# Two blocks of modulated convolutions and feed-forward layers: taps moved within SBUF, loads reordered, small work spread over the engines

**Trace summary.** How to read it: one execution, slowest core, us unless ns; L and a number is a source line. 1 busy time by engine, 2 the same in 40 slices (tenths; PEclk the granted TensorE clock), 3 DMA queues, 4 the chain that set the end, 5 groups by cost and what they waited for, 6 DMA issues and landing times.

```text
span 198.5 us, 2509 instructions; the slowest of 8 cores (192.5 to 198.5 us)
## 1 busy us (share of the span) xinstructions
PE 184.9 (93%) x972; PEld 142.0 (72%) x972; DVE 81.9 (41%) x194; ACT 52.5 (26%) x92; POOL 67.2 (34%) x62
## 2 busy tenths in 40 slices
PE   5599998669999999999999999999999999999892
PEld 5565655469877788888888888886888997744371
DVE  3476949990552334031230302421533537512314
ACT  6110446000531421432241313014000016166600
POOL 0385719910000437645716437994000000000000
PEclk9999999969999999999999999999999999999999
DMA  6299997599684999998230000000045300000005
GB/s 130 62 245 301 284 278 266 137 250 323 149 334 116 143 286 245 292 320 249 76 119 0 0 0 0 3 0 0 0 164 136 115 12 0 3 0 0 0 3 211
DMA packets 23084, 26.07 MB, mean 131 GB/s; under 512 B 1408, under 2 KB 17792, under 8 KB 22816
## 3 DMA queue, kind: packets, MB, share of 16 engines
q1 hardware_dynamic: 19648, 17.06, 31.8%
q10 hardware_dynamic: 3424, 8.85, 14.6%
HBM read 21.84 MB, written 4.06 MB: 130 GB/s over the span
## 4 chain that ended last, share of the span: by engine, by line
PE 79%; DVE 12%; DMA 3%; ACT 2%; issue 1%; DVEq 0%; ACTq 0%
PE bank L838 15%; PE bank L839 15%; PE bank L840 15%; PE bank L766 10%; PE bank L1069 3%; DMA style<-in_style 3%; PE bank L594 3%; PE bank L1105 3%; PE bank L1082 2%; ACT hid L1188 2%; PE bank L499 2%; DVE rows L743 1%; PE bank L774 1%; PE bank L1093 1%; DVE h L555 1%
## 5 line engine op out<-in xcount | busy, mean ns | idle before, releaser
L834 POOL TENSOR_TENSOR u_lo<-raw,u_hi 128x1024 fp32r<-128x1024 f32 (+1 forms) x11 | 26.5, 2406 | 57.0 <-ACT d_hi L828 57.0
L838 PE MATMUL bank<-z_hi,u_hi 128*128 128x512 f32 (+1 forms) x84 | 33.3, 396 | 0.0
L839 PE MATMUL bank<-z_lo,u_hi 128*128 128x512 f32 (+1 forms) x84 | 33.3, 396 | 0.0
L840 PE MATMUL bank<-z_hi,u_lo 128*128 128x512 f32 (+1 forms) x84 | 33.3, 396 | 0.0
L1257 DVE TENSOR_TENSOR hid<-hid,bank 128x512 f32<-128x512 f32 (+1 forms) x11 | 7.5, 686 | 58.3 <-PE bank L840 58.3
L766 PE MATMUL bank<-taps,xin 128*126 128x128 f32 (+1 forms) x192 | 24.3, 282 | 0.0
L766 PEld LDWEIGHTS bank<-taps,xin 128*126 128x126 f32 (+1 forms) x192 | 23.0, 196 | 1.3 <-issue 1.2
L840 PEld LDWEIGHTS bank<-z_hi,u_lo 128*128 128x128 f32 (+1 forms) x84 | 15.6, 186 | 4.1
L828 ACT ACTIVATE u_hi<-raw 128x1024 fp32r<-128x1024 f32 (+1 forms) x11 | 11.5, 1041 | 26.6 <-PE bank L840 14.4
L839 PEld LDWEIGHTS bank<-z_lo,u_hi 128*128 128x128 f32 (+1 forms) x84 | 15.6, 186 | 4.0
L838 PEld LDWEIGHTS bank<-z_hi,u_hi 128*128 128x128 f32 (+1 forms) x84 | 15.6, 185 | 3.9
(11 more groups left out here) (149 smaller groups left out, 256.7 us busy)
## 6 DMA issues: line engine op xcount, KB each, us to landing
taps<-kernel_rows SPq DMA_DIRECT2D x8, 768.0 KB, 12.1
raw<-in_gu ACTq DMA_DIRECT2D x10, 512.0 KB, 6.3
raw<-in_dn ACTq DMA_DIRECT2D x10, 256.0 KB, 7.1
bd<-in_bd SPq DMA_DIRECT2D x2, 768.0 KB, 11.4
kernel_rows<-h SPq DMA_DIRECT2D x4, 384.0 KB, 5.0
res<-in_xr SPq DMA_DIRECT2D x1, 1024.0 KB, 9.4
xin<-in_xc SPq DMA_DIRECT2D x1, 1024.0 KB, 13.4
x_rows<-res SPq DMA_DIRECT2D x4, 256.0 KB, 2.2
```

What stands on the lines that cost most here:

```text
L834: last = G.tensor_tensor(low, src, high.bitcast(F32), ALU.subtract)
L838: MM(dst, a_hi, b_hi, start=first, stop=False)
L839: MM(dst, a_hi, b_lo, start=False, stop=False)
L840: return MM(dst, a_lo, b_hi, start=False, stop=final)
```

**Starting point.**

- time, median of 3 runs: 200.24 us (199.68 to 200.62)
- the profiled execution: its time / span of its slowest core: 200.41 us / 198.5 us
- spans of the 8 cores: 192.5 to 198.5 us
- granted TensorE clock, by core: 0.966 to 0.999
- PE, PE weight load busy: 184.9 us (93%), 142.0 us (72%)
- DVE, ACT, POOL busy: 81.9, 52.5, 67.2 us
- DMA: 26.07 MB, mean 131 GB/s
- chain of waits by engine: PE 79%, DVE 12%, DMA 3%, ACT 2%

**Task.**

```
for block in (L0, L1):
    for typ in ('same', 'upsample', 'same', 'downsample'):      # per sample, 32 -> 32 channels, 3 taps
        s = style @ mod_w.T + mod_b                             # style (128, 64)
        weight = SCALE * w * s[:, None, :, None]
        demod = rsqrt(sum(weight * weight, axis=(2, 3)) + EPS)
        x = conv(x, weight * demod[:, :, None, None]) + b       # up/down with a [1,3,3,1] blur
    # block L0: gate_up = x @ w_gate_up.T; h = silu(gate) * up; x = x + h @ w_down.T   (512 -> 2 x 1376 -> 512)
    # block L1: x[perm] in 16 heads of 32: gelu(t @ up) @ down, put back, x = x + that
```

**Modification.** Six of the shifted copies of `h3` are now made by transfers from SBUF to SBUF; `h3` itself is a view of `taps`, and the top rows are cleared by VectorE. Parts that repeat (`bd`'s diagonal blocks, the style weights' four copies) are loaded once and spread on the chip, by ScalarE (`widen`) and by four products for one. The early loads have another order and queue, and the row ends have an input of their own. The demodulation is made for one block after the other. GpSimd makes the seeds of block L1, the bias factors and the first row ends, and starts on the weight pieces after the third stage of net values. TensorE's and VectorE's orders change.

```diff
-            sp.dma_start(kernel_rows[L][ZERO_ROWS:KERNEL_ROWS, half].rearrange("(k p) t -> p k t", p=P),
-                         h3[:, :, half]).then_inc(sems[L].kernel_out[hh], 16)
-            windows = bass.AP(tensor=kernel_rows[L].tensor, offset=g * P,
-                              ap=[[TOK, P], [CH * TOK, WINDOWS], [1, P]])
-            sp.dma_start(taps[:, :, g * P:(g + 1) * P], windows).then_inc(sems[L].taps_in[g], 16)
+SHIFTS = (1, 2, 3, -1, -2, -3)
+        h3 = taps[:, J - 1::J, :]
+        def shift_taps(q, L, hh, shifts=SHIFTS):
+            half = slice(hh * HN, (hh + 1) * HN)
+            q.wait_ge(taps_zeroed, 3)
+            q.wait_ge(sems[L].kept, len(STEPS) - 1 + hh)
+            for by in shifts:
+                n = WINDOWS // J - (by < 0)
+                to, at = (CH * by, 0) if by > 0 else (0, -CH * by)
+                m = P - CH * abs(by)
+                first = J - 1 - by
+                q.dma_start(taps[to:to + m, first:first + J * (n - 1) + 1:J, half], h3[at:at + m, 0:n, half]
+                             ).then_inc(sems[L].taps_in[hh], 16)
@@ style_products
-                last = MM(b[:, 2 * m * TB:2 * (m + 1) * TB], modw[:, m, :], cond, start=True, stop=True)
+                for j in range(J):
+                    last = MM(b[CH * j:CH * (j + 1), 2 * m * TB:2 * (m + 1) * TB], modw[:, m, :], cond,
+                              start=True, stop=True)
+        def widen(act, L):
+            act.wait_ge(sems[L].net_in, 16)
+            act.wait_ge(bd_cleared, 1)
+            if L == 1:
+                act.wait_ge(edge_sems[0].net_vals, 5)
+            for g in range(GB):
+                own = slice(CH * g, CH * (g + 1))
+                nc.scalar.activation(bd[own, :, own], compact[L][own], ACT.Copy).then_inc(sems[L].net_wide, 1)
@@ sync
-                sp.dma_start(res[:], d["xr"]).then_inc(S.res_in, 16)
-                sp.dma_start(bd[:], d["bd"][0]).then_inc(S.net_in, 16)
-                ...
+                for L in range(BLOCKS):
+                    sp.dma_start(compact[L][:], d["bd"][L]).then_inc(sems[L].net_in, 16)
+                sp.dma_start(ends[:], d["ends"]).then_inc(S.ends_in, 16)
+                sp.dma_start(xin[:, :, 0:NBLK], d["xc"]).then_inc(S.x_in[0], 16)
+                for c in range(RAWS):
+                    load_piece(sp, c)
+                for hh in range(2):
+                    shift_taps(sp, 0, hh)
+                sp.dma_start(res[:], d["xr"]).then_inc(S.res_in, 16)
                 for hh in range(2):
+                    shift_taps(sp, 1, hh)
@@ gpsimd
+                G.memset(bd[:], 0.0).then_inc(bd_cleared, 1)
+                G.memset(nx, 0.0).then_inc(ends_cleared, 1)
                 for L in range(BLOCKS):
                     second_lifts(pool, L, Link(pool, sems[L].lift2))
+                first_matrix(G, pool, 1)
                 diagonal(pool, 1)
+                first_ends(pool)
+                bias_factors(pool)
+
+                pool.wait_ge(edge_sems[0].net_vals, 4)
                 for c in range(UBUFS):
                     piece_low(pool, c)
@@ tensor
                 step(pe, 1, 3)
+                pe.wait_ge(N.kept, 3)
+                convolve(pe, 0, 0)
+                net_products(pe, 0, 3)
+                pe.wait_ge(N.kept, 4)
+                convolve(pe, 0, 1, range(0, 2))
+                net_products(pe, 0, 4)
+                convolve(pe, 0, 1, range(2, GB))
                 step(pe, 1, 4)
                 step_end(pe, 1, 4)
-                net_products(pe, 0, 3)
-                convolve(pe, 0, 0)
-                net_products(pe, 0, 4)
-                pe.wait_ge(N.kept, 4)
-                convolve(pe, 0, 1, range(0, 2))
                 net_products(pe, 0, 5)
-                convolve(pe, 0, 1, range(2, GB))
@@ scalar
                 style_root(act, False)
+                widen(act, 0)
                 group_factors(act)
-                for c in range(RAWS):
-                    load_piece(act, c)
                 ...
                 rows_high_parts(act, 0)
+                z_high_parts(act, 0)
                 for c in range(UBUFS):
                     act.wait_ge(S.piece_lo, c + 1)
                     load_piece(act, c + RAWS)
-                z_high_parts(act, 0)
                 ...
+                    if c == 4:
+                        widen(act, 1)
@@ vector
+                for w in range(J - 1):
+                    V.memset(taps[0:P - CH * (w + 1), w, :], 0.0).then_inc(taps_zeroed, 1)
                 ...
-                demodulation_start(dve, link, False)
-                demodulation_rest(link, False)
-                first_layers_factor(dve)
-                first_matrix(dve, 1)
+                demodulation(dve, link, 0)
+                first_layers_factor(dve, 0)
                 keep(dve, 0, 2)
                 keep(dve, 0, 3)
-                bias_factors(dve, link)
-                dve.wait_ge(S.res_in, 16)
-                link(V.memset(nx, 0.0))
-                ends_of_rows(0, link, range(SUBS))
+                demodulation(dve, link, 1)
+                first_layers_factor(dve, 1)
                 last_factors(dve, 0, bank[6])
                 keep(dve, 0, 4)
+                keep(dve, 0, 5)
                 keep(dve, 1, 0)
-                keep(dve, 0, 5)
                 keep(dve, 1, 1)
                 ...
                 keep(dve, 1, 3)
-                keep(dve, 1, 4)
                 net_values(dve, 0, link, 3)
                 net_values(dve, 0, link, 4)
+                keep(dve, 1, 4)
```

More of the change, by code:

```diff
@@ L76 @@
 ALL = BLOCKS * LAYERS
-ZERO_ROWS = (J - 1) * CH
-KERNEL_ROWS = ZERO_ROWS + 3 * P
+SHIFTS = (1, 2, 3, -1, -2, -3)
 PAIRS = ALL // 2
-MODW, MODB = 0, PAIRS * P
+MODW, MODB = 0, PAIRS * CH
 BIAS, COND = MODB + ALL, MODB + 2 * ALL
@@ L118, in __init__ @@
         self.net_in = sem("net_in")
+        self.net_wide = sem("net_wide")
         self.vec = sem("vec")
@@ L126, in __init__ @@
         self.kept = sem("kept")
-        self.zeros_out = sem("zeros_out")
-        self.kernel_out = [sem(f"kernel_out{hh}") for hh in range(2)]
-        self.taps_in = [sem(f"taps_in{g}") for g in range(SUBS)]
+        self.taps_in = [sem(f"taps_in{hh}") for hh in range(2)]
         self.x_in = [sem(f"x_in{part}") for part in range(3)]
@@ L139, in __init__ @@
             self.res_in = sem("res_in")
+            self.ends_in = sem("ends_in")
             self.x1_out = [sem(f"x1_out{part}") for part in range(3)]
@@ L201, in build @@
         group_tables = top.enter_context(nc.semaphore("group_tables"))
+        taps_zeroed = top.enter_context(nc.semaphore("taps_zeroed"))
+        net_factors = top.enter_context(nc.semaphore("net_factors"))
+        ends_cleared = top.enter_context(nc.semaphore("ends_cleared"))
+        ends_scaled = top.enter_context(nc.semaphore("ends_scaled"))
+        bd_cleared = top.enter_context(nc.semaphore("bd_cleared"))
         third_in = top.enter_context(nc.semaphore("third_in"))
@@ L206, in build @@
         x1_rows = nc.dram_tensor("x1_rows", [TB, CH, J, NBLK], F32, kind="Internal").ap()
-        kernel_rows = [nc.dram_tensor(f"kernel_rows_{L}", [KERNEL_ROWS, TOK], F32, kind="Internal").ap()
-                       for L in range(BLOCKS)]
         const = sb("const", [P, CONST_COLS])
@@ L250, in build @@
         bd = sb("bd", [P, LAYERS * KT, P])
-        h = sb("h", [P, 7, TOK])
+        compact = [sb(f"compact_{L}", [P, LAYERS * KT, CH]) for L in range(BLOCKS)]
+        ends = sb("ends", [P, 2, SUBS, 2, J])
+        h = sb("h", [P, 4, TOK])
         seeds = (h[:, 0, :], second_seed[:])
         r0, h1b = [t[0:KT * CH] for t in seeds], [t[KT * CH:P] for t in seeds]
-        h1a, h2a, h2b, h3 = h[:, 1, :], h[:, 2, :], h[:, 3, :], h[:, 4:7, :]
+        h1a, h2a, h2b = h[:, 1, :], h[:, 2, :], h[:, 3, :]
         taps = sb("taps", [P, WINDOWS, TOK])
+        h3 = taps[:, J - 1::J, :]
         xin = sb("xin", [P, TB, NBLK + 2])
@@ L370, in demodulation_sums, with demodulation @@
             V.tensor_scalar(to, x, EPS, None, ALU.add).then_inc(summed, 1)
-        def demodulation_start(dve, link, first):
+        def demodulation(dve, link, block=None):
+            first = block is None
             dve.wait_ge(roots, 1 if first else 2)
-            y = (first_dj if first else dj)[:]
+            own = None if first else slice(block * LAYERS, (block + 1) * LAYERS)
+            v, y = (first_va[:], first_dj[:]) if first else (va[:, own, :], dj[:, own, :])
             link(V.reciprocal(y, y))
-        def demodulation_rest(link, first):
-            v, y = (t[:] for t in ((first_va, first_dj) if first else (va, dj)))
             link(V.scalar_tensor_tensor(v, v, -0.5, y, ALU.mult, ALU.mult))
@@ L389, in diagonal @@
             pool.wait_ge(const_in, 16)
-            pool.wait_ge(demodulated, 1)
+            pool.wait_ge(demodulated, L + 1)
             eye = ident[0:CH, 0:CH].unsqueeze(1).to_broadcast([CH, TB, CH])
@@ L401, in second_factor, with first_layers_factor @@
```

(92 more changed lines are left out.)

**Outcome.** The edit saved 3.0% of the run time.

| | before | after |
|---|---|---|
| time, median of 4 runs each | 199.96 us (199.12 to 200.62) | 193.49 us (193.1 to 194.22) |
| ratio, 95% interval | | 0.9697 (0.9658 to 0.9736) |
| the profiled execution / span of its slowest core | 200.41 / 198.5 us | 193.38 / 191.5 us |
| spans of the 8 cores | 192.5 to 198.5 us | 188.4 to 191.5 us |
| DMA, HBM read | 26.07, 21.84 MB | 20.40, 14.21 MB |

A forecast was written before the change was run, and what follows sets the result against it. It took the work before TensorE's feed-forward products, held by row-end values, taps through memory and the first load, as the bound; terms summed to 5.5 to 6 us, 5 counted, giving 195.2 us, range 192.8 to 198.2.

The forecast's parts named there:

- The row ends' wait vanishes: Before the feed-forward products: holding GpSimd back unstretches VectorE's row-end values, so TensorE's waits of 3.16 and about 0.8 us nearly vanish.
- The first taps near 32 us: Before the first convolution: one hop between SBUF places from about 27 us lands the first half near 32 us.
- New waits of about 1 us: In TensorE's front part: some 1 us of new waits for net values and edge rows, taken off the saving.
- The clock's share: First convolution's 24 records run at the later pace, 0.7 us less than 3.53 us; the part after it another 0.3 us.
- The first load gives 1 us: At the kernel's start: the first load, 5.96 us, shrinks from 280 KB to 88 KB and gives about 1 us.
- Seeds and demodulation off VectorE give 1 us near 22 us: Moving 1.49 us of seeds and a share of the demodulation off VectorE gives about 1 us by earlier keeps.
- GpSimd's late pieces cost nothing: GpSimd's delayed weight pieces, about 3.7 us each from 40 us, are still in time for the products at 54 us.
- what the front part saved moved the end one for one: From the feed-forward products, near 59.8 us, TensorE is hardly idle, so any front saving moves the end equally.

**Why the prediction was right, and which of its terms were off.**

The prediction was 195.2 us, with a range of 192.8 to 198.2; 193.5 us were measured.

**Main cause.** Two waits lay over each other ahead of the feed-forward products, and the change removed both. VectorE's values for the row ends were stretched by GpSimd's subtractions, and the taps took a round trip through memory. With GpSimd not held back the changed kernel took 199.2 us instead of 193.5 (4.8 us by the ratios to the kernel before), with only the memory path put back 200.0 (5.6 us), with both 199.9 (5.9 us, of the 6.1 that the whole change is worth by its ratio). GpSimd held back in the kernel before gave 200.1 against 200.5: there seven of eight cores then waited up to 4.4 us for the taps from memory. Either half alone is worth little.

What the change saves ahead of these waits counts only once they are gone. With both put back, the first product for the row ends still started at 24.7 us in the median, against 27.0 in the kernel before, but from there to the feed-forward products it took 32.4 us, against 29.8 before and 26.3 after. Two things were not measured: SBUF transfers alone in the kernel before, and TensorE's new order (the first convolution ahead of the third net product), which every variant of the changed kernel kept. How much of the 5.6 us for the memory path hangs on that order is open.

**The row ends' wait vanishes: right.** The prediction put 5 us of VectorE's work down to stretching beside GpSimd, and TensorE's waits of 3.16 and 0.8 us to it. Timeline of VectorE's additions, slowest core before and then slowest core after (the third group stood at 37.21 us before, 2.37 us, and stands at 31.99 us after, 0.34 us):

```profile
32.54 1.07 DVE L672 TENSOR_TENSOR net_two<-net_two,bt 128x96 f32<-128x96 f32 x1
...
35.38 1.79 DVE L672 TENSOR_TENSOR net_one<-net_one,bt 128x92 f32<-128x92 f32 x2
...
39.50 1.40 DVE L678 TENSOR_TENSOR net_two<-net_one 128x176 f32<-128x176 f32 x1
```

```profile
29.37 0.26 DVE L705 TENSOR_TENSOR net_two<-net_two,bt 128x96 f32<-128x96 f32 x1
...
31.54 0.42 DVE L705 TENSOR_TENSOR net_one<-net_one,bt 128x92 f32<-128x92 f32 x2
...
32.25 0.34 DVE L711 TENSOR_TENSOR net_two<-net_one 128x176 f32<-128x176 f32 x1
```

The four groups took 1.07, 1.79, 2.37 and 1.40 us before and 0.26, 0.42, 0.34 and 0.34 after, 5.3 us less, and both waits are gone. Where GpSimd alone was no longer held back, the additions stretched again and TensorE waited 3.6 us on the slowest core. The Trainium skill, "SBUF — State Buffer", section "Who interferes with whom", says that a VectorE instruction with two SBUF inputs contends with a GpSimd instruction that reads SBUF, and that one with at most one SBUF input outside the 2-port performance modes does not. The trace agrees: beside GpSimd's subtractions an operation with a PSUM input took 0.23 us, as without them, and one with two SBUF inputs 2.36 us instead of 0.34.

**The first taps near 32 us: right.** The prediction had one hop between SBUF places land the first half of the taps near 32 us. The first convolution began at 31.3 us in the median, 32.6 on the slowest core, 6.1 to 6.4 us behind the first net product on every core. The twelve transfers for block L0 were issued within 8.1 us from 26.1 us, and no core's TensorE waited for them.

**New waits of about 1 us: right.** In the changed kernel TensorE waits 0.3 us for the values of the fourth net product and 0.8 us for the edge rows, on every core.

**The clock's share: too small.** The prediction took 0.7 us for the first convolution and 0.3 us behind it, from two rows of one core. From the first net product to the feed-forward products, TensorE's busy time on the slowest core fell by 1.8 us (26.9 to 25.1) and its waits by 2.8 (3.9 to 1.1); in the median of the cores the busy time fell by 1.0. The clock before was lost to different degrees: after a wait of 1.3 us core 0 kept 1.00 and was busy for 25.4 us of the stretch; core 7, after 4.4 us, fell to 0.51 and was busy for 27.7. Of four cores that waited 3.15 or 3.16 us, two fell to 0.66 in the mean of the 5 us from 40 us and two kept 1.00, so the length of the wait does not foretell it by itself. How much the clock takes was measured by filling the wait with idle products: with GpSimd not held back, the stretch took 31.7 us in the median with the wait empty and 30.3 with it filled, so of the 5.4 us that it had lost against 26.3, 4.0 are the lateness and 1.4 the clock. The Trainium skill, "TensorE: Matmul & The Clock Gate", section "HAM oscillation — how this bites in real kernels", describes such a fall behind a wait for DMA, with the next products at the lower clock; the trace agrees for a wait for DMA (4.4 us for the taps in the kernel before with GpSimd held back, then 0.66), and here it also came behind a wait for VectorE (core 7, 4.4 us, then 0.51).

**The first load gives 1 us: right in size.** The first step came 1.4 us earlier in the median. With the 192 KB loaded again, for nothing, it came 1.0 us later and the kernel took 194.9 us, 1.3 us more by the ratio; the intervals overlap, so the start of the step shows it better than the time.

**Seeds and demodulation off VectorE give 1 us near 22 us: the size fits, the cause is open.** From the first step to the first net product the cores took 15.8 us in the median before and 14.9 after (means 15.5 and 14.5). But the slowest core of each kernel took 15.8 and 16.1 us, so the core that set the time gained nothing here. On the slowest core of before TensorE waited only 0.2 us for VectorE at this place; cores 3, 6 and 7 waited 1.8 to 2.2 us. On the slowest core after, the granted clock was 0.50 from 10 to 15 us, where four others had 1.00. This part was not undone alone.

**GpSimd's late pieces cost nothing: right.** The first was ready at 41.4 us, 11 us before its use, and the 138.8 us behind are unchanged, so what the front part saved moved the end one for one, as predicted.

The prediction's mechanism held, and its evidence was thin. Its terms add up to 6.0 us, of which it counted 5 without saying why; 6.5 were measured. It read one core, the slowest, and so missed that the clock cost some cores up to about 3 us. And it added the parts as if each were worth its share alone: neither half of the pair is, and the gain ahead of them was not either.

**What to carry to other kernels.**

When two waits end close together, price them as a pair: here either one put back cost 4.8 or 5.6 us, both together 5.9, so a trial of one alone on the kernel before (200.1 against 200.5 us) would have been discarded. Look at every core before pricing a stretch: here the cores differed by 4.2 us in the same instructions before, 1.8 us of it in waits and 2.3 us in TensorE's busy time, where a wait was paid a second time in the clock. An engine that works ahead for later, as GpSimd did here, can be made to wait if its work has room (11 us here) and its work stretches the additions that the other engines are waiting for.

**What the runs showed of the hardware that was not expected.**

- One GpSimd subtraction of 2.35 us made a VectorE addition that needs 0.34 us take 2.36, ending within 0.2 us of it, and the next subtraction did the same to the next addition: 6.3 us of stretch for five small additions with GpSimd not held back (0.89, 3.01, 2.36 and 1.40 us against 0.26, 0.42, 0.34 and 0.34).
- Twenty-six records on a zero tile in TensorE's wait held the granted clock at 1.00 on all cores; with the wait empty it was 0.51 to 0.93 from 40 to 45 us, 0.51 on the core that had waited 3.6 us and was slowest.
- A wait of the same length left the clock at 1.00 on some cores and not on others: of four cores of the kernel before that waited 3.15 or 3.16 us, two fell; with GpSimd held back in it, one that waited 2.33 us fell to 0.66 and one that waited 2.40 us kept 1.00.
- Sixteen products of 32 columns took 0.46 to 0.66 us as 32 records (L322) on the eight cores, where four of 128 columns that gave the same values had taken 1.08 to 1.92 us as 8 records (L316).
- With the taps loaded from memory and GpSimd held back in the kernel before, the first convolution came 9.3 us behind the first net product on one core and 13.7 on another; with SBUF transfers it came 6.1 to 6.4 us behind it on all eight.
